# Two-layer graph network on one core: the sums of gathered rows placed in front of the radial step on TensorE

### What does this kernel compute?

```python
h = jnp.maximum(_layernorm(x), 0.0)
# layer 1
support = x @ W_neighbor
gathered = support[edge_src] * edge_weight[:, None]
act_neighbor = jax.ops.segment_sum(gathered, edge_dst, num_segments=N_NODES)
return act_self + act_neighbor + bias
...
# layer 2, the radial network
r = jax.nn.silu(edge_rbf @ M1)
r = jax.nn.silu(r @ M2)
r = jax.nn.silu(r @ M3)
tpw = (r @ M4).reshape(-1, 4, C)
...
msg0 = jax.ops.segment_sum(m0e, rcv, num_segments=n)
msg1 = jax.ops.segment_sum(m1e, rcv, num_segments=n)
```

### What does the change do?

In the main rounds of the first edge pass, TensorE calls `sums` before `step_a` instead of between `step_b` and `step_c`. In halves without a radial step, `sums` also comes before a chunk that stood in front of it, if there is one. The 4 units left over keep their order, and so do the other engines.

```diff
@@ -887,6 +887,7 @@
                             tile = pz * NTR + k * len(TILED) + (TILED.index(i) + 1 if i in TILED else 0)
                             for j in range(2):
                                 m = V_SUM[i] + j
+                                sums(use, k9, i, j)
                                 if j < STEPS[i]:
                                     step_a(k, m)
                                 for _ in range(spot[2 * j]):
@@ -894,7 +895,6 @@
                                     c += 1
                                 if j < STEPS[i]:
                                     step_b(k, m)
-                                sums(use, k9, i, j)
                                 if j < STEPS[i]:
                                     step_c(k, m)
                                 if j == 0 and i in TILED:
```

### What does the profiler show before the change?

The page is one execution under the profiler, slowest core; times in us unless marked ns, Lnnn a source line. Parts: engine busy times, 40 slices in busy tenths (PEclk is TensorE's granted clock), DMA queues, the critical chain, the costliest instruction groups (busy, mean ns, idle before and its releaser), DMA issues. The chain is left out here.

```text
span 4213.8 us, 88515 instructions
## 1 busy us (share of the span) xinstructions
PE 3736.1 (89%) x23398; PEld 2830.1 (67%) x23398; DVE 2881.2 (68%) x7520; ACT 2030.8 (48%) x6662; POOL 2868.4 (68%) x3000
## 2 busy tenths in 40 slices
PE   3999998989999999987999999999999999999974
PEld 2676777767676767676666666666666666666654
DVE  6646555554646464645888888888888888888866
ACT  4434333343434343426555555555555555555532
POOL 5676776767676666652777777777777777777712
PEclk9999999999999999999999999999999999999987
DMA  6555555555555454556444445454544454444423
GB/s 206 158 139 155 142 149 145 145 151 140 159 135 160 130 157 135 154 151 233 132 134 132 134 132 134 131 134 132 134 132 134 131 134 132 133 132 132 134 79 116
DMA packets 633403, 596.45 MB, mean 142 GB/s; under 512 B 414102, under 2 KB 485927, under 8 KB 632376
## 3 DMA queue, kind: packets, MB, share of 16 engines
q0 software_dynamic: 142384, 386.86, 32.9%
q1 hardware_dynamic: 453156, 146.30, 14.2%
q10 hardware_dynamic: 37576, 59.98, 4.1%
HBM read 500.61 MB, written 92.25 MB: 141 GB/s over the span
## 5 line engine op out<-in xcount | busy, mean ns | idle before, releaser
L1188 POOL DMA_INDIRECT work<-up_tab,work x1616 | 1539.8, 953 | 497.1 <-issue 450.0
L628 POOL DMA_INDIRECT acc<-h_tab,edge_sb x1328 | 1255.4, 945 | 575.0 <-issue 480.4
L1471 ACT ACTIVATE work<-work 128x64 f32<-128x64 f32 x4848 | 1201.3, 334 | 835.9 <-DMA work<-up_tab,work 835.9
L1499 PE MATMUL ps<-mlp,work 128*128 128x128 f32 x3232 | 763.7, 318 | 151.1 <-DVE work L1544 139.7
L1499 PEld LDWEIGHTS ps<-mlp,work 128*128 128x128 f32 x3232 | 492.4, 192 | 479.7 <-issue 292.5
L1486 PE MATMUL ps<-m_diag,work 128*128 128x512 f32 x1616 | 803.1, 620 | 10.3 <-DMA work<-r_tab 10.3
L819 PEld LDWEIGHTS ps<-work,acc 128*128 128x128 f32 x5312 | 640.4, 193 | 113.3 <-issue 98.0
L819 PE MATMUL ps<-work,acc 128*128 128x128 f32 x5312 | 649.8, 276 | 10.4 <-DVE work L950 10.4
L1502 PE MATMUL ps<-mlp,work 128*128 128x32 f32 x3232 | 628.6, 277 | 0.0
L660 ACT ACTIVATE edge_sb<-edge_sb 128x128 bf16<-128x128 bf16 x867 | 284.6, 391 | 513.4 <-DVE edge_sb L972 491.6
L1501 PE MATMUL ps<-mlp,work 128*128 128x32 f32 x3232 | 497.4, 236 | 0.0
(11 more groups left out here) (241 smaller groups left out, 4055.9 us busy)
## 6 DMA issues: line engine op xcount, KB each, us to landing
r_tab<-acc ACTq DMA_DIRECT2D x202, 256.0 KB
work<-r_tab SPq DMA_DIRECT2D x202, 256.0 KB
work<-up_tab,work POOLq DMA_INDIRECT x1616
acc<-h_tab,edge_sb POOLq DMA_INDIRECT x1328
mlp<-in_edge_attr SPq DMA_DIRECT2D x198, 64.0 KB
h_tab<-work SPq DMA_DIRECT2D x10, 640.0 KB, 6.7
work<-x_tab SPq DMA_DIRECT2D x1, 6400.0 KB, 21.4
x_tab<-mlp ACTq DMA_DIRECT2D x50, 125.0 KB
```

The lines of the kernel that those rows point to most:

```text
L628: pool.indirect_dma_start(out=rows_1[:, s, q, :], out_offset=None, in_=h_tab, in_offset=bass.IndirectOffsetOnAxis(ap=idx_1[:, i % 3, q:q + ...
L1188: pool.indirect_dma_start(out=rows_g[:, s, q, :], out_offset=None, in_=table, in_offset=bass.IndirectOffsetOnAxis(ap=idx[:, s, q:q + 1], a ...
L1471: last = nc.scalar.activation(x1s[:, j, v, g, :], rows_g[:, s, q, (v + 1) * C:(v + 2) * C], ACT.Copy, scale=sh[:, s, a:a + 1])
L1499: nc.tensor.matmul(bank[:, 0:4 * W], pair[:, 2, :], hot[:, 1:5, :].rearrange("p a w -> p (a w)"), start=(g == 0), stop=False)
```

### What were the times without the change?

| | |
|---|---|
| Median of 3 runs | 4214.34 us (4211.13 to 4217.43) |
| Profiled execution | 4215.61 us, span 4213.8 us |
| Granted TensorE clock, mean | 0.982 |
| TensorE matmul busy | 3736.1 us (89%) |
| VectorE busy | 2881.2 us (68%) |
| ScalarE busy | 2030.8 us (48%) |
| GpSimd busy | 2868.4 us (68%) |
| `sums` matmuls (L819) | 5312, 649.8 us busy, 10.4 us idle before |
| gathers (L628) | 1328, 1255.4 us busy, 575.0 us idle before |

### What was predicted before the run?

The prediction took TensorE to set the pace in the first edge pass, GpSimd close behind. A loss of 40 us less 13 gained gave +27, shaded to +20: 4234 us, between 4200 and 4264.

### Did it help?

Run time stayed within half a per cent, up by 0.33%.

| | before | after |
|---|---|---|
| median of 8 runs each, same chip | 4213.08 us (4208.73 to 4217.43) | 4227.32 us (4221.59 to 4231.71) |
| span of the profiled execution | 4213.8 us | 4229.9 us |
| TensorE busy | 3736.1 us | 3738.9 us |
| last attribute transpose of the pass starts at | 1839.7 us | 1856.5 us |

The ratio is 1.0033, 95% interval [1.0022, 1.0044]: 0.33% slower, 14.2 us by the medians. In the profiled pair the difference is 16.1 us; the first edge pass ends 16.8 us later, so the rest of the program gives 0.7 us back and holds none of the loss.

A forecast was written before the change was run, and what follows sets the result against it.

The forecast's parts named there:

- TensorE sets the pace; earlier releases of gather buffers buy nothing: First edge pass, 200 to 1850 us: TensorE is behind, GpSimd close, so releasing gather buffers earlier gains nothing.
- The wait of the third product for the first SiLU stays: TensorE's main wait in the first edge pass, 117.9 us, was to remain, nothing new standing between second and third products.
- 13 us back from the attribute copy: First product's weights wait 29.5 us for the attribute copy; 13 us counted as gain, much of it overlapping running products.
- 0.75 us at 54 places because one-hot rows come late at the next even unit: After odd units, VectorE's one-hot rows come 0.6 to 0.9 us late, 6 places in each of 9 rounds: 40 us lost.
- The sum: Whole program: 40 us lost less 13 us gained is +27 us, shaded to +20.
- the 7 us: Shading of the total from +27 to +20 us, since VectorE may run further ahead than drawn.
- Once lost, nothing gives it back: What the first edge pass loses, put at 40 us for late one-hot rows, no later part of the program recovers.

### Why was the prediction right in the direction, and where its path was wrong?

**The cause of the measured outcome.** The change made the kernel 14.2 us slower (ratio 1.0033) because TensorE now does about 1.8 us of sums ahead of the first histogram chunk of an odd unit (units are numbered from 0 in a round), and not between that chunk and the next two. The end of that chunk starts VectorE's work for the unit (add, one-hot rows, attribute copy, comparisons, then pieces on ScalarE). That work starts later against the unit's second and third chunks, and these or what follows them wait: counted from one attribute transpose on TensorE to the next, four of the odd units 1 to 11 went from 9.69 to 10.11 us, the first to 10.48 and the last from 8.35 to 8.79, 2.9 us a round. With the sums moved in those units alone the kernel was 0.25% slower than before; with them moved only in the even units the odd units were at 9.69 us again and the kernel at the time of before within the interval (ratio 1.0006); and with the whole change but 0.64 us less VectorE work at that place (two of four one-hot matrices left out, so that its sums are incomplete) the odd units fell to 9.84 us and the kernel to 0.22% under before. Shown, then, is that the loss lies in the odd units and that the greater part of it hangs on VectorE's work there. The 0.15 us that stayed in each of units 1 to 9 are the second chunk's, whose pieces ScalarE now has ready late; that is read from the trace and no run tests it.

**"TensorE sets the pace; earlier releases of gather buffers buy nothing": right.** GpSimd's wait for sums rose from 83.1 to 108.2 us. Gathers came near the limit only with the sums between the second and the third product, 133 us faster: GpSimd then waited 18.9 us for sums in 1500 us.

**"The wait of the third product for the first SiLU stays": right**, 117.9 us before and 117.2 after. The prediction read this as a fixed cost. With the sums between the second and the third product it went, and the kernel took 4082.85 us. That was the largest thing in the profile of before, 0.75 us of idle time at most of its 183 places, and 1.0 us from start to start where its filling was followed.

**"13 us back from the attribute copy": too small.** The prediction took the 29.5 us that the first product's weights waited for the attribute copy at less than half, since much of it overlaps running products. The wait went to zero, and the intervals show 2.6 us gained a round, 23 us in 9 rounds: most of it didn't overlap. The 0.21 us of a place is that wait: in an even unit before, the first product started 0.55 us behind the chunk and the second 1.00 us behind the first; behind unit 11, where the copy had long been made, it was 0.44 and 0.89.

**"0.75 us at 54 places because one-hot rows come late at the next even unit": the failed step.** The chain was nearly the right one, VectorE and ScalarE behind the first chunk of an odd unit; the place was wrong. The list of waits has sums waiting for one-hot rows 9 times (12.7 us) in 200 to 1850 us, and 9 times before as well (10.4 us); below that list's limit they are late by 0.14 us at unit 12 and 0.17 at unit 13, 2 places a round and not 6 of 0.75 us. The prediction took no account of the products of a tile of nodes, which stand between the third chunk and the next unit's sums in five of the six odd units (L855 and L857: 1.3 us from their start to the sums behind them). They cover the one-hot rows (in unit 1 these are ready 0.87 us behind the start of the third chunk, and the sums start 1.74 us behind it); nothing covers the third chunk, which by its distance from the sums before it comes 0.63 us late in unit 1 and 0.27 us late in units 3 to 9, and the second is 0.14 us late. That the total came near is luck: 2.9 us a round in units 1 to 11 and 0.9 us elsewhere, 34 us in 9 rounds, against the 40 predicted for another wait.

**The sum.** Predicted +40 - 13, shaded to +20 with no row for the 7 us. Read from the rounds: +34 - 23 = +11 us. The profiled pair has 16.8 us at the end of the pass: 3.4 us more are its half-speed stretches (an estimate), and 2.2 us were lost up to the first transpose of the first round. The clock's part isn't a steady effect of the change: its stretches in the pass added up to between 3.4 and 27.3 us in the profiles of before, after and the six other variants, and the mean granted clock of the runs is 0.982 for both kernels. That the forecast of +20 lay near the measured +14.2 owes something to one term being too large and the other too small.

**"Once lost, nothing gives it back": right.** The pass ended 16.8 us later, the program 16.1.

### What carries over to other kernels?

When a block of work moves on the engine that sets the pace, look past the waits next to it: ask which instruction of the skipped ones starts a chain on other engines, and what stood between that one and the one that needs the chain's end. Filler belongs where the engine waits today, here between the second product and the third, and behind what starts the longest chain; the same 16 products cost 14 us in front of the step and saved 133 us in the middle of it. Price a TensorE wait from start to start of its products in an undisturbed place, not by the idle time beside it.

### What did the runs show of the hardware?

TensorE stands idle behind each jump back to the start of the round, and the profile shows nothing that it waits for: 1.6 to 2.3 us, 8 times, whether the first product (before, the first line) or the sums (after, 17.2 us in all) come first. In some rounds its clock then falls to half for a few microseconds: in one round of the changed kernel the sums behind the jump take 2.52 us and the first products 1.91 us, where it is 2.02 and 1.06 behind a jump at full clock.

```profile
PE ps L778 <- issue: 14.8, 8, 2.1
...
1261.74 2.52 PE L819 MATMUL ps<-work,acc 128*128 128x128 f32 x16 [2.08 <-issue]
1264.06 1.91 PE L778 MATMUL ps<-acc,m_sb 128*128 128x128 f32 x8
```

The clock was granted either in full or in half, 2.4 or 1.2 GHz, and the 0.72 of the window above is a mean over both. The Trainium skill, "TensorE: Matmul & The Clock Gate", Part 1 ("What's actually happening"), names the same two states and says that in three kernels only these two were measured, values in between being inferred; this case's records agree: read in windows of 0.5 us over the pass of the changed kernel, the clock is 0.50 or 1.00 except where a window holds a change. The same idle time came in rounds with and without the fall (2.26 us in the first round, at full clock), so its length alone doesn't decide it. The record of the clock seems not to be complete: at 76.45 us, before the rounds, four products of the first node tile (L857) take 1.91 us, where 1.03 is usual, and the clock is written as 1.00.
